# Two exponentials in front on ScalarE, the maxima transposed before the third burst, their row sent by GpSimd

### Which function is being tuned?

```python
def _L0_xattn_ref(Q, K, V, Wq, bq, Wk, bk, Wv, bv, Wo, bo):   # H = 16 heads, DH = 8
    q = _split_heads(Q @ Wq + bq)
    k = _split_heads(K @ Wk + bk)
    v = _split_heads(V @ Wv + bv)
    scores = jnp.einsum('bhqd,bhkd->bhqk', q, k) / jnp.sqrt(jnp.float32(DH))
    attn = jax.nn.softmax(scores, axis=-1)
    out = jnp.einsum('bhqk,bhkd->bhqd', attn, v)
    out = out.transpose(0, 2, 1, 3).reshape(Q.shape[0], -1, D)
    return out @ Wo + bo
...
x = x + jnp.tanh(g_xattn[0]) * _L0_xattn_ref(_layernorm(x, axis=-1), ctx_1024, ctx_1024, ...)   # 1500 keys
```

### What does the change do?

The extra row chunk of slot 8 goes to slot 3, and both chunks of slot 8 stand ahead of its piece. The transpose of the maxima moves from the end of slot 9 to ahead of that slot's second score tile and of its burst of value products. On ScalarE the exponential of slot t+1 moves ahead of the piece at t = 1, 5 and 9; in slot 9 the copy to `negrow` thus follows two exponentials. The DMA of the row is issued by GpSimd, under a semaphore of its own.

```diff
-        PER_T = [2, 3, 2, 2, 2, 3, 2, 2, 3]
+        PER_T = [2, 3, 2, 3, 2, 3, 2, 2, 2]
...
-                if rows:
-                    sp.wait_ge(sem("negrow_done"), b + 2)
-                    sp.dma_start(q_st[96:97, o, :].bitcast(fp32).rearrange("a (m c) -> a m c", m=RT),
-                                 negrow[:, :].bitcast(fp32)).then_inc(sem(f"q_stacked{o}"), 16)
...
-                    pe.wait_ge(sem(f"q_stacked{par}"), q_count(b))
+                    wait(pe, sem(f"q_stacked{par}"), q_count(b))
+                    pe.wait_ge(sem(f"row_placed{par}"), 16 * (b // 2 + 1))
...
                     if attn and (t == 0 or t % BURST != 2):
                         scores(b, t)
                     row_chunk()
+                    if rows and t == 9:
+                        pe.wait_ge(sem("max_done"), b + 2)
+                        tp(bank[SBANK][0:RT, 0:128], negmax[:, :], ident).then_inc(sem("max_T"), 1)
+                    if t == 8:
+                        row_chunk()
                     if burst:
                         row_chunk()
                         scores(b, t + 1)
...
-                    if rows and t == 9:
-                        pe.wait_ge(sem("max_done"), b + 2)
-                        tp(bank[SBANK][0:RT, 0:128], negmax[:, :], ident).then_inc(sem("max_T"), 1)
...
+            def exponentials(b, t):
+                act.wait_ge(sem("st_done"), NT * b + t + 1)
+
+                wait(act, sem("pv_done"), NT * b + t - RING + 1)
+                A(probs[0:KT, (NT * b + t) % RING, :].rearrange("p (a c) -> p a c", a=2),
+                  ps_all[0:KT, 2 * (t % 2):2 * (t % 2) + 2, 0:2 * GC], ACT.Exp).then_inc(sem("exp_done"), 1)
...
-                    if attn:
-                        act.wait_ge(sem("st_done"), NT * b + t + 1)
...
+                    if attn and (t == 0 or t % BURST != 2):
+                        exponentials(b, t)
+                    if attn and t % BURST == 1:
+                        exponentials(b, t + 1)
                     if t < len(pieces(b)):
                         piece(b, *pieces(b)[t])
                     if rows and t == 9:
                         act.wait_ge(sem("max_T"), b + 2)
...
+            def place_maxima(b):
+                pool.wait_ge(sem("negrow_done"), b + 1)
+                pool.dma_start(q_st[96:97, b % 2, :].bitcast(fp32).rearrange("a (m c) -> a m c", m=RT),
+                               negrow[:, :].bitcast(fp32)).then_inc(sem(f"row_placed{b % 2}"), 16)
...
             diagonal(-1)
+            place_maxima(0)
             diagonal(0)
+            place_maxima(1)
             load_late()
             diagonal(1)
+            place_maxima(2)
...
             for b in range(2, NB - 2):
                 diagonal(b)
+                place_maxima(b + 1)
+            place_maxima(NB - 1)
```

More of the change, by code:

```diff
@@ L225, in q_count @@
         def q_count(b):
-            return 16 * 13 * (b // 2 + 1) - (0 if b % 2 else 16 * 12)
+            return 16 * 12 * (b // 2 + 1) - (0 if b % 2 else 16 * 12)
         def act_rounds(n):
@@ L791, in body @@
                 for t in range(NT):
-                    if attn:
-                        act.wait_ge(sem("st_done"), NT * b + t + 1)
-                        wait(act, sem("pv_done"), NT * b + t - RING + 1)
-                        A(probs[0:KT, (NT * b + t) % RING, :].rearrange("p (a c) -> p a c", a=2),
-                          ps_all[0:KT, 2 * (t % 2):2 * (t % 2) + 2, 0:2 * GC], ACT.Exp).then_inc(sem("exp_done"), 1)
+                    if attn and (t == 0 or t % BURST != 2):
+                        exponentials(b, t)
+                    if attn and t % BURST == 1:
+                        exponentials(b, t + 1)
                     if t < len(pieces(b)):
@@ L802, in body @@
                         if b >= 0:
-                            act.wait_ge(sem(f"q_stacked{b % 2}"), q_count(b))
+                            act.wait_ge(sem(f"row_placed{b % 2}"), 16 * (b // 2 + 1))
                         A(negrow[:, :], bank[SBANK][0:RT, 0:128], ACT.Copy).then_inc(sem("negrow_done"), 1)
@@ L1074, in _ @@
             dve.wait_ge(sem("w1_loaded"), 16)
-            dve.wait_ge(sem("q_stacked1"), 16 * 13 * NB // 2)
+            dve.wait_ge(sem("q_stacked1"), 16 * 12 * NB // 2)
             for e in range(3):
@@ L1331, in diagonal @@
                     pool.wait_ge(sem("row_mm"), SROWS * (b + 1))
-                    pool.wait_ge(sem(f"q_stacked{b % 2}"), q_count(b))
+                    wait(pool, sem(f"q_stacked{b % 2}"), q_count(b))
                 for k, (dst, src) in enumerate(((qd_hi, q_hi), (qd_lo, q_lo))):
@@ L1364, in _ @@
                 diagonal(b)
+                place_maxima(b + 1)
+            place_maxima(NB - 1)
             pool.wait_ge(sem("w1_loaded"), 16)
-            pool.wait_ge(sem("q_stacked1"), 16 * 13 * NB // 2)
+            pool.wait_ge(sem("q_stacked1"), 16 * 12 * NB // 2)
             pool.wait_ge(sem("st_done"), NT * NB)
```

### What does the profiler show before the change?

One profiled execution on the slowest core, in us unless ns is written; L12 is line 12 of the kernel. 1 busy time (PEld: TensorE's weight loads), 2 busy tenths in 40 slices (PEclk: granted clock), 3 DMA queues, 4 the chain that ended last, 5 costly groups with the idle time before them and its releaser, 6 DMA issues.

```text
span 417.3 us, 7864 instructions
## 1 busy us (share of the span) xinstructions
PE 337.1 (81%) x3202; PEld 256.5 (61%) x3202; DVE 246.3 (59%) x470; ACT 212.7 (51%) x330; POOL 73.3 (18%) x83
## 2 busy tenths in 40 slices
PE   7892599798998997989989898679869968898235
PEld 6460466676667675766677677567648753567124
DVE  3494265465665756656656614757678961234795
ACT  1431256456555555565553655558636753544553
POOL 2840530400203003002000001613138110000000
PEclk9697599899999999999999999869968986999855
DMA  4395932794915727439157072330000000000000
GB/s 136 148 220 153 203 107 76 164 250 138 209 50 139 160 79 167 97 97 206 51 141 156 20 259 101 130 131 29 1 0 0 2 0 0 2 2 3 0 0 22
DMA packets 14452, 40.14 MB, mean 96 GB/s; under 512 B 3640, under 2 KB 7536, under 8 KB 14416
## 3 DMA queue, kind: packets, MB, share of 16 engines
q1 hardware_dynamic: 13072, 36.18, 32.6%
q0 software_dynamic: 1344, 3.46, 3.3%
HBM read 18.13 MB, written 0.23 MB: 44 GB/s over the span
## 4 chain that ended last, share of the span: by engine, by line
PE 57%; DVE 20%; DMA 8%; ACT 7%; issue 5%; POOL 2%; SPq 0%; DVEq 0%; ACTq 0%; POOLq 0%
PE bank L393 10%; PE banks L449 8%; PE bank L471 7%; DVE rowmax L1044 7%; DMA q_st<-negrow 6%; PE bank L381 5%; PE bank L370 5%; PE banks L623 3%; DVE k_lo L1054 3%; PE bank L366 2%; DMA ctx_nat<-ctx_in 2%; PE bank L731 2%; DVE xn L970 1%; PE banks L560 1%; PE banks L561 1%
## 5 line engine op out<-in xcount | busy, mean ns | idle before, releaser
L1044 DVE TENSOR_REDUCE rowmax<-bank 128x1 f32<-128x500 f32 x168 | 108.3, 674 | 61.9 <-PE bank L471 61.1
L796 ACT ACTIVATE probs<-banks 125x896 f32<-125x896 f32 x96 | 86.4, 911 | 29.2 <-PE banks L449 25.9
L471 PE MATMUL bank<-k_hi,qd_hi 128*128 128x500 f32 x168 | 76.7, 489 | 8.2 <-DVE rowmax L1044 4.9
L449 PE MATMUL banks<-q_st,k_st 97*125 97x224 f32 x384 | 62.5, 289 | 22.6 <-DMA q_st<-negrow 21.3
L449 PEld LDWEIGHTS banks<-q_st,k_st 97*125 97x125 f32 x384 | 54.2, 194 | 30.0 <-issue 22.6
L471 PEld LDWEIGHTS bank<-k_hi,qd_hi 128*128 128x128 f32 x168 | 31.1, 195 | 30.3 <-DVE rowmax L1044 21.9
L393 PE MATMUL bank<-probs,v_aug 125*18 125x112 f32 x1536 | 41.5, 260 | 1.0 <-ACT probs L796 1.0
L1335 POOL TENSOR_TENSOR qd_hi<-q_hi,early 128x896 fp32r<-128x896 f32 x8 | 13.5, 1691 | 144.2 <-DMA q_st<-negrow 138.6
L393 PEld LDWEIGHTS bank<-probs,v_aug 125*18 125x18 f32 x1536 | 35.4, 98 | 3.8 <-ACT probs L796 1.2
L786 ACT ACTIVATE v_aug<-bank 125x512 f32<-125x512 f32 x21 | 12.7, 605 | 41.6 <-PE bank L381 41.6
L1114 DVE TENSOR_TENSOR h_lo<-h_f,h_hi 128x448 fp32r<-128x448 f32 x32 | 25.1, 801 | 5.3 <-ACT h_f L838 4.8
(11 more groups left out here) (243 smaller groups left out, 520.4 us busy)
## 6 DMA issues: line engine op xcount, KB each, us to landing
k_st<-k_hi SPq DMA_DIRECT2D x64, 187.5 KB, 4.4
ctx_nat<-ctx_in SPq DMA_DIRECT2D x10, 750.0 KB
k_st<-k_lo SPq DMA_DIRECT2D x32, 187.5 KB, 4.2
ctx<-ctx_in SPq DMA_DIRECT2D x6, 750.0 KB
w_sb<-w_in POOLq DMA_DIRECT2D x1, 2048.0 KB, 19.1
q_st<-qd_hi SPq DMA_DIRECT2D x56, 28.0 KB
late<-late_in POOLq DMA_DIRECT2D x1, 861.5 KB, 5.1
q_st<-qd_lo SPq DMA_DIRECT2D x28, 28.0 KB
```

Source lines behind the costliest of these rows:

```text
L449: last = mm(bank[2 * (t % 2) + g // 2][0:KT, GC * (g % 2):GC * (g % 2) + GC], k_st[0:97, par, g, KT * t:KT * t + KT], q_st[0:97, par, GC * ...
L471: mm(bank[SBANK + u % 2][:, 0:CH], qd_hi[:, o, 128 * c:128 * c + 128], k_hi[:, o, CH * m:CH * m + CH], start=True, stop=True).then_inc(sem ...
L796: A(probs[0:KT, (NT * b + t) % RING, :].rearrange("p (a c) -> p a c", a=2), ps_all[0:KT, 2 * (t % 2):2 * (t % 2) + 2, 0:2 * GC], ACT.Exp). ...
L1044: V.tensor_reduce(rowmax[:, u:u + 1], bank[SBANK + u % 2][:, 0:CH], AX.X, ALU.max)\
```

### How long did it take before?

| what | value |
|---|---|
| time, median of 3 runs | 417.7 us (416.9 to 420.65) |
| the profiled execution's own time | 419.09 us |
| its span | 417.3 us |
| TensorE (PE) matmul busy | 337.1 us, 81% |
| VectorE (DVE) | 246.3 us, 59% |
| ScalarE (ACT) | 212.7 us, 51% |
| GpSimd (POOL) | 73.3 us, 18% |
| mean granted TensorE clock | 0.905 of full speed |
| score matmuls' idle time put down to the row of maxima | 21.3 us in 8 waits |

### Faster or slower?

Run time went up by 4.1%.

The changed kernel takes 435.78 us (median of 4 runs), the kernel before 419.17 us beside it: ratio 1.0406, 95% interval 1.0301 to 1.0511. It is slower by about 4%. The profiled execution's span grows from 417.3 to 430.4 us, that is by 13.1 us; the traced execution, 432.22 us, is the shortest of the four.

A forecast was written before the change was run, and what follows sets the result against it. It took TensorE as busy nine tenths of each steady batch, gated at its end by the row of maxima (1.46 us idle). With 0 us per batch and 2 us once at the start, 417.7 - 2 = 415.7 us, range 411 to 420.

The forecast's parts named there:

- no loss in the steady batches: Batches of about 28 us: the gate at each batch's end stays where it was, 0 us gained per batch.
- 2 us gained at the start: Start: the first row, 10.27 us in SyncE's queue before, lands sooner in its own queue; 2 us, counted once.
- the gate at each batch's end: New batch's first scores, waiting for the row of maxima: 101.1 + 2.4 = 103.5, against 103.53 before, so unmoved.
- the copy 0.5 us sooner: ScalarE, batch end: maxima transposed about 2 us sooner, but behind two exponentials the copy ends near 101.1, only 0.5 us sooner.
- 2.4 us to land from GpSimd's queue: Row's DMA at batch end: 2.4 us taken, from small loads' 2.2 minimum and 3.3 median, against 1.85 before.
- 3.3 us as the way to a slower time: Rival: row takes 3.3 us, seven batches lose 0.9 us each, 6.3 in all, 422 us; slower by over 1%: 0.15.

### Why was the prediction wrong?

It forecast 415.7 us (411 to 420), with no loss in the steady batches and 2 us gained at the start. The measured 435.78 us lie outside.

**What it had right, in part by luck.** It said that the gate at each batch's end, the new batch's first scores, which wait for the row of maxima, would not move: the copy 0.5 us sooner, behind two exponentials, and then 2.4 us to land from GpSimd's queue in place of 1.85. With the two overlaps described below taken out again, a batch is 27.74 us against 27.83, and the whole kernel takes 422.68 us beside 421.20: the new order by itself gains nothing. But the terms were off and cancelled. In that kernel the copy ends 0.29 us sooner, GpSimd issues the row 0.29 us behind it where SyncE took 0.02, the row lands after 1.64 us in place of 1.87, and TensorE starts 0.25 us behind the landing in place of 0.09. In the changed kernel itself three gates idle 1.21 to 1.25 us against 1.46 before and one 1.46; two idle 1.97 and 2.12 us, where the row took 2.40 and 2.17 us to land, and the last one 4.65.

**The step that failed, the main cause.** It counted nothing for what GpSimd and SyncE would do once the row's wait was off them. The old wait for the row's landing was also what kept GpSimd's products into qd (`diagonal`), and the load of w2, out of the way. With both held back again, and all else of the change kept, the ratio to the kernel before falls from 1.0406 to 1.0046.
- GpSimd's products now meet VectorE's product into o_all, the normalised output of the batch before. In four batches that takes 2.3 to 3.3 us in place of 0.39, the reductions of the row chunks start late, and TensorE waits 0.9 to 1.9 us for them in three of the four. With the products into qd held back until VectorE was done, the time fell from 429.89 to 422.68 us (w2 held back in both): 7.2 us, or 4.7 by the ratios to the kernel before.
- The 2 MB load of w2, the second weights of a feed-forward part, now goes out 3.7 us ahead of the last row of maxima. That row lands after 5.09 us in place of 1.84, and TensorE idles 4.65 us in place of 1.45. With w2 held back until the row had landed, the time fell from 427.44 to 422.68 us (the products held back in both): 4.8 us, or 2.5 by the ratios; the first of the two times is from two runs only.

Both prices hold part of a second loss: after some of the waits TensorE's granted clock falls from 2.4 to 1.2 GHz for some microseconds, as over the 8 us after the last gate, where it is 0.57 of full speed (1.00 with both overlaps out).

The Trainium skill, page "SBUF — State Buffer", section "Who interferes with whom", says that a VectorE instruction with two inputs in SBUF contends with a GpSimd instruction that reads SBUF, and that the second to issue blocks until the first has finished. The trace of the changed kernel agrees that VectorE's product is held up, but not for one instruction only: it takes 3.28 us and ends 0.26 us after GpSimd's second product. The reductions, which read PSUM, keep their 0.67 us beside GpSimd in the kernel before.

**The terms that were mis-sized.** It took 2.4 us for a row in GpSimd's queue and named 3.3 us as the way to a slower time. The median was 2.0 us and three of the rows took 1.6 to 1.7, so that rival did not happen; the slower time came from elsewhere. At the start it counted 2 us, since the first row would land sooner in a queue of its own. It took 9.29 us, and 8.4 to 9.9 us in four more kernels with GpSimd's queue, against 10.27 us in the kernel before and 11.8 and 12.4 us in two more with SyncE's: sooner by 0.4 to 4 us, with most of the wait left. The first gate varies from 44.1 to 47.5 us over the five and from 46.6 to 48.3 us over the three, so the 2.63 us seen in one profile are not shown to be a gain of the change. Nor are the 1.31 us of the second batch: it ran at full clock there, but in three of the other kernels with this start it took 29.0 to 29.1 us at a mean of 0.94, as in the kernel before.

The Trainium skill, page "DMA: Bandwidth & Descriptors", section "Issuing engines are not separate DMA queues", says that transfers run on the same 16 DMA engines whichever engine started them. Here the 9.29 us agree with that.

### What carries over to other kernels?

Before a wait is taken off an engine that isn't on the path, list what the wait held back besides its own purpose: which engines the freed instructions will meet, and which large transfers will now be issued ahead of a small urgent one. Where a gate is to open sooner, look for a second condition right behind the first: with both overlaps out and the copy of the maxima put ahead of one exponential, the row left a microsecond earlier and landed when it had landed before, beside the context load, and the kernel took 420.60 us against 420.73 before. And price two suspected costs with four kernels, neither, each alone and both, on one chip where it can be done; the differences then say whether they add up. Here 7.2 and 4.8 us are 12.0 of 13.1, but the kernel with both costs ran at another time than the other three, so that they add up is not shown.

### What did the runs show of the hardware?

- Two GpSimd products of 1.7 us each, one right behind the other, did not always both hold VectorE up. Its product waited for both when it began 0.3 to 1.3 us into the first (2.3 to 3.3 us in all, in the changed kernel and with w2 held back), but in the kernel before with `diagonal` released early it slipped in between them at 0.95 and 1.5 us into the first (0.98 and 0.40 us). What decides that stays open.
- A row of 3.5 KB issued 3.7 us behind a 2 MB load in another queue landed after 5.09 us; with that load held back it took 1.6 to 1.7 us. A queue of its own didn't let it pass.
- TensorE's clock did not follow the length of the wait alone. After 1.46 us of idle time the kernel before kept 2.4 GHz in five batches running; the changed kernel, after the same 1.46 us at 219.19, ran that stretch at a mean of 0.94.
